# Attention kernel: the values' matmuls ahead of the first tile of maxima in each head's third step

### What does this kernel compute?

```python
def _gn(v, G=32, eps=1e-5):          # over groups of channels
    ...
    return ((g - m) / jnp.sqrt(s + eps)).reshape(v.shape)

qkv = xs @ in_proj_w.T + in_proj_b
q, k, v = jnp.split(qkv, 3, axis=-1)
...
scores = jnp.einsum('bhqd,bhkd->bhqk', q, k) / jnp.sqrt(jnp.float32(D_HEAD))
attn = jax.nn.softmax(scores, axis=-1)
out = jnp.einsum('bhqk,bhkd->bhqd', attn, v)
out = out @ out_proj_w.T + out_proj_b
...
x = x + attention(_gn(x))
```

### Which lines change?

In the third step of each head, TensorE issues the four matmuls of `values` (for the step two before) ahead of the first tile of maxima of the next head, and no longer behind it. The waits move with their matmuls; no other engine's program changes.

```diff
@@ -1001,9 +1001,9 @@
                         pe.wait_ge(gn_step, 4 * b + 8)
                     if c:
                         run_chain(c, js)
+                    values(s - LAG)
                     if maxes:
                         next_max(hd + 1, maxes[0])
-                    values(s - LAG)
                 else:
                     if maxes:
                         next_max(hd + 1, maxes[0])
```

### What did one profiled run look like?

How to read it: one execution, slowest core, us unless ns; L and a number is a source line. 1 busy time by engine, 2 the same in 40 slices (tenths; PEclk the granted TensorE clock), 3 DMA queues, 4 the chain that set the end, 5 groups by cost and what they waited for, 6 DMA issues and landing times.

```text
span 3785.6 us, 45148 instructions
## 1 busy us (share of the span) xinstructions
PE 3614.9 (95%) x15968; PEld 2871.5 (76%) x15968; DVE 2803.9 (74%) x2707; ACT 2236.9 (59%) x2422; POOL 2454.9 (65%) x1360
## 2 busy tenths in 40 slices
PE   7888889999999999999999999999999999999998
PEld 5666667777777777777787777877777777777876
DVE  6777777777777777777777777777777777777772
ACT  4655565656665666555656566656565656665652
POOL 2655666766676667666666676667666766676763
PEclk9999999999999999999999999999999999999998
DMA  3322233333332333333332433233333333322343
GB/s 101 96 78 88 84 109 112 108 132 111 118 106 101 129 122 120 103 118 106 121 119 94 140 108 129 98 102 136 113 118 104 106 132 105 126 95 84 120 150 125
DMA packets 184575, 423.25 MB, mean 112 GB/s; under 512 B 21920, under 2 KB 32800, under 8 KB 184352
## 3 DMA queue, kind: packets, MB, share of 16 engines
q1 hardware_dynamic: 184352, 420.37, 32.9%
HBM read 326.18 MB, written 93.72 MB: 111 GB/s over the span
## 4 chain that ended last, share of the span: by engine, by line
PE 75%; DVE 10%; ACT 5%; issue 4%; POOL 3%; DMA 2%; SPq 1%; POOLq 0%; DVEq 0%; ACTq 0%
PE ps_c L885 23%; PE ps_m L915 10%; PE ps_s L994 8%; PE ps_s L996 8%; PE ps_o L945 7%; PE ps_o L948 7%; PE ps_c L903 7%; DVE sums L812 4%; ACT work L650 2%; POOL pl L555 2%; PE ps_m L1025 2%; DVE nmx L736 2%; DMA qb<-max_row 1%; ACT work L661 1%; ACT ph L654 1%
## 5 line engine op out<-in xcount | busy, mean ns | idle before, releaser
L555 POOL TENSOR_TENSOR pl<-work,ph 128x1024 fp32r<-128x1024 f32 x768 | 1873.9, 2440 | 1184.6 <-DVE sums L812 844.2
L650 ACT ACTIVATE work<-ps_s 128x1024 f32<-128x1024 f32 x768 | 785.0, 1022 | 1081.3 <-PE ps_s L996 1077.9
L736 DVE TENSOR_REDUCE nmx<-ps_m 128x1 f32<-128x1024 f32 x764 | 932.4, 1220 | 361.9 <-PE ps_m L915 361.8
L812 DVE TENSOR_TENSOR sums<-sums,work 128x1024 f32<-128x1024 f32 x576 | 890.8, 1547 | 108.0 <-ACT work L650 104.9
L654 ACT ACTIVATE ph<-work 128x1024 fp32r<-128x1024 f32 x768 | 815.2, 1061 | 24.3
L915 PE MATMUL ps_m<-ka,qa 128*128 128x512 f32 x1528 | 504.5, 411 | 97.6 <-POOL qa L517 46.7
L994 PE MATMUL ps_s<-qa,ka 128*128 128x512 f32 x1536 | 515.5, 417 | 33.6 <-DMA qb<-max_row 32.3
L945 PE MATMUL ps_o<-ph,v 128*128 128x512 f32 x1536 | 488.2, 399 | 2.3 <-DVE work L825 2.3
L996 PE MATMUL ps_s<-qb,kb 65*128 65x512 f32 x1536 | 490.1, 401 | 0.0
L948 PE MATMUL ps_o<-pl,v 128*128 128x512 f32 x1536 | 484.9, 397 | 3.4 <-POOL pl L555 3.4
L885 PE MATMUL ps_c<-xh,wqk_h 128*128 128x512 f32 x1152 | 454.3, 394 | 8.8 <-DVE xl L698 7.3
(11 more groups left out here) (144 smaller groups left out, 4598.4 us busy)
## 6 DMA issues: line engine op xcount, KB each, us to landing
w_h<-wo_hi_scratch SPq DMA_DIRECT2D x86, 384.0 KB, 4.3
w_l<-wo_lo_scratch SPq DMA_DIRECT2D x86, 384.0 KB, 5.3
wqk_h<-w_hi_scratch SPq DMA_DIRECT2D x84, 384.0 KB, 4.2
wqk_l<-w_lo_scratch SPq DMA_DIRECT2D x84, 384.0 KB, 4.6
work<-inv_scratch SPq DMA_DIRECT2D x96, 256.0 KB, 3.6
o_scratch<-oh SPq DMA_DIRECT2D x94, 256.0 KB, 2.0
o_scratch<-ol SPq DMA_DIRECT2D x94, 256.0 KB, 2.3
work<-x_dram SPq DMA_DIRECT2D x90, 256.0 KB, 3.0
```

Of the source, the lines that this page charges most:

```text
L555: nc.gpsimd.tensor_tensor(pl[:, s % 2, :], p_f[:, s % 2, :], ph[:, s % PH, :].bitcast(F32), ALU.subtract).then_inc(p_lo, 1)
L650: nc.scalar.activation(p_f[:, s % 2, :], ps_s[:], ACT.Exp, scale=SCALE).then_inc(p_exp, 1)
L736: nc.vector.tensor_reduce(nmx[:, hd % 2, m:m + 1], bank[:], AX_X, ALU.max, negate=True).then_inc(max_done, 1)
L812: nc.vector.tensor_tensor(sums[:], p_f[:, (s - 1) % 2, :] if t == 1 else sums[:], p_f[:, s % 2, :], ALU.add).then_inc(p_sum, 1)
```

### How long did it take before?

| | |
|---|---|
| time, median of 3 runs | 3797.82 us (3794.8 to 3798.38) |
| the profiled execution's own time | 3787.35 us |
| its span in the trace | 3785.6 us |
| TensorE (PE) busy | 3614.9 us, 95% |
| VectorE (DVE) busy | 2803.9 us, 74% |
| GpSimd (POOL) busy | 2454.9 us, 65% |
| ScalarE (ACT) busy | 2236.9 us, 59% |
| share of TensorE in the chain that ended last | 75% |
| mean granted TensorE clock | 0.986 |

### What was predicted before the run?

TensorE was nearly always busy, so its standing time counted. About 80 heads losing 8 to 24 us, less 10 times 0.26 us, gave 5 to 21 us lost: 3810 us predicted, range 3790 to 3826.

### Faster or slower?

The kernel needs nearly the same time, 0.17% more.

The changed kernel takes 3803.95 us (median of 16 runs, 3799.72 to 3809.25), the kernel before 3797.69 us (16 runs, 3794.1 to 3802.9): a ratio of 1.0017, 95% interval 1.0011 to 1.0024. It is slower by 6.3 us.

The account below looks back on a forecast made before the run.

Parts of the forecast that it names:

- The values fill the wait ahead of the first tile: Third step of each head: the four moved matmuls, 0.92 us, fill up to 0.92 us of TensorE's wait there.
- The second tile returns 2.1 us after the first and TensorE stands for 0.7 us: With only the scores between the tiles, TensorE arrives after 1.4 us and waits some 0.7 us for the first tile's reduction.
- 80 heads lose 0.1 to 0.3 us each: About 80 heads, where the second tile comes later than before, lose 0.1 to 0.3 us each, 8 to 24 us together.
- About 10 heads with long waits gain 0.26 us each, 2.6 us: Heads whose wait for the queries is over 0.92 us, about 10 by estimate, gain 2.36 - 2.1 = 0.26 us each.
- The strongest objection: Many of the 41 waits are about 0.9 us and hidden by the values: 3779 us; faster was given 0.20.

### Why the prediction had the direction right and the size at about double

The prediction was 3810 us, 12 us slower; the kernel became 6.3 us slower.

**The main cause.** Moving the values' four matmuls ahead of the first tile of maxima exchanges one wait of TensorE for another. They had stood between the first tile and the second, and had covered the 1.22 us in which VectorE reduces the first; only the scores are left there. TensorE's idle time ahead of the first tile fell from 55.6 to 22.4 us, and ahead of the second it rose from 1.6 to 42.0 us. When the first tile's reduction was cut to half its columns and nothing else was changed, the same cut made the changed kernel some 39 us faster and the kernel before 4.5 us faster, and the new order was then 29.6 us ahead of the old one. So the order is good in itself, and the wait behind it turns a gain of about 30 us into a loss of 6.

**The values fill the wait ahead of the first tile: right.** The third step went from 4.99 to 4.49 us at the median head.

**The second tile returns 2.1 us after the first and TensorE stands for 0.7 us: right in kind, too much in size.** It was 1.94 us and 0.40 us of idle time. The 0.85 us between a tile and its reduction, taken from the old order, held a part in which VectorE was still at its running sum, as the timeline of the kernel before has it for the head with 0.20 us of wait, where the reduction began at 2044.90 us:

```profile
2043.34 1.65 DVE L812 TENSOR_TENSOR sums<-sums,work 128x1024 f32<-128x1024 f32 x1
```

With the tile later, VectorE was free and began after 0.66 us. Against that, a stop costs more than the idle time shown, for in these traces the record of a matmul lasts 0.40 us where the next one starts after 0.23 us. By that estimate 0.40 + 0.17 us make up most of the 0.64 us by which the fourth step grew.

**80 heads lose 0.1 to 0.3 us each: right.** With the change in the last seven images alone (83 heads) the kernel was 15.1 us slower, 0.18 us for each head, with the gains of the heads among them that had longer waits already taken off.

**About 10 heads with long waits gain 0.26 us each, 2.6 us: the term that was mis-sized.** With the change in the first image alone (12 heads) the kernel was 6.3 us faster. There were 18 heads in which the first tile waited over 0.92 us for the copy, not 10, and the gain of each was read from a head at the full clock. The longest waits, 2.99 to 4.11 us, all lie in six heads of the first image, in five of which TensorE has no projection chain to run in that step. The rows ahead of the prediction gave only the longest wait (4.1 us); what followed such a wait was not looked up. The eighth head of the kernel before, in the timeline:

```profile
358.03 1.19 PE L915 MATMUL ps_m<-ka,qa 128*128 128x512 f32 x2 [4.09 <-POOL qa L517]
359.02 1.05 PE L945 MATMUL ps_o<-ph,v 128*128 128x512 f32 x2
...
359.87 1.05 PE L948 MATMUL ps_o<-pl,v 128*128 128x512 f32 x2
```

Behind the 4.09 us of standing still, four matmuls took 1.71 us (359.02 to 360.73, where the scores begin) instead of 0.92, and the second tile came 4.40 us after the first instead of 2.36. The stretches of that time, with TensorE's granted clock as the third column from the end:

```profile
348.00:352.00 4.00, 4.00 (x23) 3.46 (x22) 2.40 (x3) 2.06 (x3) 3.86 (x4) 1.00 0.83 268
...
358.00:362.00 4.00, 3.97 (x9) 3.14 (x10) 1.87 (x2) 0.00 (x0) 1.45 (x2) 0.50 0.28 70
```

The clock was at 1.00 before the wait and at 0.50 behind it, 1.2 GHz in place of 2.4. The same head of the changed kernel, timeline and stretch:

```profile
352.19 0.70 PE L945 MATMUL ps_o<-ph,v 128*128 128x512 f32 x2 [1.18 <-DVE work L825]
...
355.12 0.70 PE L915 MATMUL ps_m<-ka,qa 128*128 128x512 f32 x2 [1.76 <-POOL qa L517]
```

```profile
355.00:359.00 4.00, 3.29 (x12) 2.10 (x12) 2.96 (x3) 2.08 (x2) 2.98 (x2) 1.00 0.21 70
```

In this head the values break the long wait into 1.18 and 1.76 us, the clock stays at 1.00 through both steps, and the matmuls keep their pace. But breaking the wait did not always keep the clock. In the fourth head of the changed kernel it was broken in the same way (1.20 and 1.77 us), and the timeline and the stretch behind it are:

```profile
190.15 1.19 PE L915 MATMUL ps_m<-ka,qa 128*128 128x512 f32 x2 [1.77 <-POOL qa L517]
191.14 1.05 PE L994 MATMUL ps_s<-qa,ka 128*128 128x512 f32 x2
...
192.85 1.05 PE L915 MATMUL ps_m<-ka,qa 128*128 128x512 f32 x2
```

```profile
190.15:195.40 5.25, 5.25 (x12) 3.81 (x13) 3.10 (x3) 2.08 (x2) 2.89 (x2) 0.50 0.18 50
```

The clock is at 0.50 here as it was in the kernel before, and the head gains all the same: the values, which took 1.70 us at the lower clock behind the wait, now run inside it, and the slow scores (1.71 us) give VectorE the time to reduce, so that the second tile comes 2.70 us after the first, without a wait, where it came after 4.40 us.

The third and fourth steps together went from 12.62 to 11.10 us in the fourth head, from 11.74 to 10.51 in the sixth (clock at 0.50 behind the wait in both kernels), from 12.55 to 9.93 in the eighth, and from 12.38 to 8.02 in the tenth, where the copy began 1.86 us after the third step and not 3.40 us, and no wait for it was left; why it came earlier was not followed up. The eleventh and twelfth did not gain (25.5 us together before, 26.3 after). All six gave 8.9 us, 1.5 us for each head where 0.26 us had been put. The Trainium skill, "TensorE: Matmul & The Clock Gate", Part 1, says that the engine runs at half its clock when it has been idle and at the full one when it has been busy. The granted clock of 1.00 ahead of the 4.09 us wait and of 0.50 behind it agrees.

**The strongest objection** was that hidden waits of the copy would make the kernel faster, 3779 us. The waits were hidden, and the second tile took the time back. With the change in all heads the time went under that of the kernel before only where that wait was taken away, by the half reduction: 3756.84 us.

**What stays open.** The first two profiles differ by 20.6 us where the medians differ by 6.3. In the trace of the kernel with the change in the first image alone, the seven images that kept the order of before had 41.4 us of wait ahead of the first tile instead of 28.6; that could account for 13 us of it. Which of the two is the usual case for the kernel before, no run counted. It is open, too, why the clock was kept behind one broken wait and fell behind another.

### What carries over to other kernels?

Before matmuls are moved into a wait, look at what they were covering where they stood: the distance from a tile to the next use of its buffer (1.94 us here: start of the reduction, its length, and the way back) must still be filled by what is left (1.40 us of tile and scores). When a wait is moved, add up the steps behind it as well: chain work laid between the first two tiles removed the wait there (42.0 to 5.4 us of idle time), and it came back three tiles later (15.4 to 41.9 us). Look at the pace of the instructions behind the longest waits, for a wait that lets the clock fall costs more than its length (four matmuls took 1.71 us behind it instead of 0.92), and work that can be put into it is saved at the slow pace.

### What did the runs show of the hardware that was not expected?

The copy of the queries by GpSimd takes 0.60 to 0.61 us, or 1.48 to 1.69 us, and nothing between. In four traces (before, after, the old order with chain work between the tiles, the change in the first image alone) every long one ran beside VectorE's running sum and began at the same time as it or behind it (1 ns ahead at the most); those that began at least 4 ns ahead of the sum took 0.61 us although it ran beside them. From 11 to 41 of 192 copies were long in these traces, so a difference of a few nanoseconds between the starts went with some 0.9 us ahead of a tile, and two traces of one order differed by it: the same seven images in the old order had 5 long copies in one and 16 in the other. The Trainium skill, "GPSIMD Engine Reference", Key points, says that GpSimd shares its SBUF interfaces with VectorE and meets contention with VectorE's instructions that have two SBUF inputs; the running sum is one, and the trace agrees, with 0.61 against 1.49 us.

A wait of TensorE that is broken by four matmuls can still let the clock fall. In the four traces in which the first image has the old order, all 20 unbroken waits of 3.73 to 4.11 us were followed by a granted clock of 0.50. In the four with the new order there, 14 such waits were broken by the values into about 1.2 us (twice 0.96 in the tenth head) and 1.75 to 1.78 us, and in 10 of these heads the clock fell to 0.50 in the same two steps all the same.
